# First stage of a transformer-layer kernel: weight loads issued beside the first x tiles, without holds between the DMA queues, and the order of work rewritten

### What does this kernel compute?

```python
def _layernorm(x, axis=-1, eps=1e-5):
    m = jnp.mean(x, axis=axis, keepdims=True)
    v = jnp.var(x, axis=axis, keepdims=True)
    return (x - m) / jnp.sqrt(v + eps)
...
        q = jnp.einsum('bim,ghmd->bghid', x, w_aq)
        k = jnp.einsum('bim,gmd->bgid', x, w_ak)
        v = jnp.einsum('bim,gmd->bgid', x, w_av)
        q = _rope(q)
        k = _rope(k)
        qk_mult = jnp.asarray(D_HEAD ** (-0.25), dtype=x.dtype)
        s = jnp.einsum('bghid,bgjd->bghij', q * qk_mult, k * qk_mult)
...
        p = jax.nn.softmax(s, axis=-1)
        o = jnp.einsum('bghij,bgjd->bghid', p, v)
        r = jnp.einsum('bghid,ghdm->bim', o, w_ao)
...
        gate = _qlinear(x, wq_gate, s_gate)
        gate = jax.nn.silu(gate)
        up = _qlinear(x, wq_up, s_up)
        return _qlinear(gate * up, wq_down, s_down)
...
    x = x + _L0_attn_ref(_layernorm(x, axis=-1), L0_attn_w_aq, L0_attn_w_ak, L0_attn_w_av, L0_attn_w_ao)
    x = x + _L0_ffn_ref(_layernorm(x, axis=-1), L0_ffn_wq_gate, L0_ffn_s_gate, L0_ffn_wq_up, L0_ffn_s_up, L0_ffn_wq_down, L0_ffn_s_down)
```

### Which lines change?

The three waits of the x queue for weights (value weight 3, key weights 0 and 2) are taken out, and so is the wait of the weight queue in front of key weight 2. The weight queue now starts when the second quarter of tile 0 is there, where it waited for tile 4. The list of the first stage is rewritten: the first tiles and value-weight pieces alternate, and behind them come tile, transposes, a tile of values and a group of keys in turn. The steps are the same in number and kind.

```diff
--- before.py
+++ after.py
@@ -38,87 +38,85 @@
 def stage_a(T, K, V, W, Q, N, S, A, X):
 
     S(0)
+    A(0)
+    T(0)
+    W(0, 0)
     S(1)
-    A(0)
-    S(2)
-    T(0)
-    S(3)
     A(1)
-    A(2)
     T(1)
-    A(3)
-    S(4)
-    T(2)
-    T(3)
-    W(0, 0)
     W(1, 0)
-    W(2, 0)
-    S(5)
-    W(3, 0)
-    S(6)
-    A(4)
     W(0, 1)
     W(1, 1)
-    A(5)
+    S(2)
+    A(2)
+    T(2)
+    W(2, 0)
     W(2, 1)
-    T(4)
-    W(3, 1)
-    W(0, 2)
-    W(1, 2)
-    W(2, 2)
-    W(3, 2)
+    for t in range(3):
+        W(t, 2)
+    S(3)
+    A(3)
+    T(3)
+    for i in range(3):
+        W(3, i)
+    S(4)
     V(0)
+    A(4)
     V(1)
-    S(7)
     V(2)
     V(3)
+    T(4)
+    S(5)
     V(4)
+    A(5)
+    K(0, 0)
     T(5)
+    S(6)
+    V(5)
     A(6)
-    K(0, 0)
     K(0, 1)
     T(6)
+    S(7)
+    V(6)
+    A(7)
+    K(0, 2)
+    T(7)
     S(8)
-    A(7)
-    V(5)
-    V(6)
-    T(7)
-    K(0, 2)
-    S(9)
+    V(7)
     A(8)
     K(0, 3)
+    S(9)
+    T(8)
+    K(1, 0)
+    A(9)
+    V(8)
     S(10)
+    T(9)
+    K(1, 1)
+    A(10)
+    V(9)
     S(11)
-    T(8)
+    T(10)
+    K(1, 2)
+    A(11)
+    V(10)
     S(12)
-    A(9)
-    K(1, 0)
+    T(11)
+    K(1, 3)
+    A(12)
+    V(11)
     S(13)
-    V(7)
-    T(9)
-    A(10)
-    V(8)
-    A(11)
-    K(1, 1)
-    A(12)
-    T(10)
-    V(9)
-    K(1, 2)
+    T(12)
+    K(2, 0)
     A(13)
-    T(11)
     S(14)
-    S(15)
-    V(10)
-    K(1, 3)
-    T(12)
-    A(14)
-    K(2, 0)
-    A(15)
-    V(11)
     T(13)
     K(2, 1)
+    A(14)
+    S(15)
     T(14)
     K(2, 2)
+    A(15)
     T(15)
     K(2, 3)
     K(3, 0)
@@ -348,14 +346,11 @@
         y.dma_start(mask.ap(), dmask).then_inc(const_in, 16)
         for t in range(2, 6):
             x_load(t)
-        y.wait_ge(wv_in[3], 16)
         x_load(6)
         x_load(7)
-        y.wait_ge(wk_in[0], 16)
         y.dma_start(cosT[0].ap()[:, 0:512], dcos[:, 0:512]).then_inc(tab_in, 16)
         y.dma_start(sinT[0].ap()[:, 0:512], dsin[:, 0:512]).then_inc(tab_in, 16)
         x_load(8)
-        y.wait_ge(wk_in[2], 16)
         x_load(9)
         x_load(10)
         y.dma_start(cosT[0].ap()[:, 512:1024], dcos[:, 512:1024]).then_inc(tab2_in, 16)
@@ -398,12 +393,10 @@
             y.wait_ge(o_out[t], 16 * 4)
 
     def gpsimd(q):
-        q.wait_ge(x_in[4], 16)
+        q.wait_ge(x0_in[1], 16)
         for i in range(4):
             q.dma_start(wv[i].ap(), dwv[i]).then_inc(wv_in[i], 16)
         for g in range(G):
-            if g == 2:
-                q.wait_ge(x_in[1], 32)
             q.dma_start(wk[g].ap(), dwk[g]).then_inc(wk_in[g], 16)
         q.wait_ge(xln_done, NT)
         for h in range(3):
```

### What did one profiled run look like?

One profiled execution on the slowest core, in us unless ns is written; L12 is line 12 of the kernel. 1 busy time (PEld: TensorE's weight loads), 2 busy tenths in 40 slices (PEclk: granted clock), 3 DMA queues, 4 the chain that ended last, 5 costly groups with the idle time before them and its releaser, 6 DMA issues.

```text
span 1388.3 us, 22345 instructions; the slowest of 8 cores (1383.4 to 1388.3 us)
## 1 busy us (share of the span) xinstructions
PE 1348.3 (97%) x7504; PEld 665.4 (48%) x7504; DVE 849.9 (61%) x1501; ACT 594.1 (43%) x694; POOL 125.0 (9%) x208
## 2 busy tenths in 40 slices
PE   2999999999999998999999999999999999999998
PEld 1455466666654443444444444444444444444443
DVE  5488577777774355887787878777787213031313
ACT  5575277777772344555545455544544000000000
POOL 1000021221110000000000000000001000000000
PEclk9999999999999998999999999999999999999999
DMA  7962133334125435444455444444455649485751
GB/s 209 231 233 46 31 62 62 62 64 80 27 45 169 176 129 118 85 82 83 90 91 92 91 88 82 83 84 91 91 92 106 142 75 201 77 186 90 163 112 64
DMA packets 40862, 145.27 MB, mean 105 GB/s; under 512 B 5040, under 2 KB 5168, under 8 KB 36656
## 3 DMA queue, kind: packets, MB, share of 16 engines
q0 software_dynamic: 24768, 90.19, 36.8%
q1 hardware_dynamic: 15984, 53.66, 12.2%
HBM read 217.23 MB, written 16.78 MB: 169 GB/s over the span
## 4 chain that ended last, share of the span: by engine, by line
PE 96%; DMA 2%; ACT 1%; DVE 0%; issue 0%; SPq 0%; ACTq 0%; DVEq 0%; POOLq 0%
PE ps L697 38%; PE ps L737 22%; PE ps L534 8%; PE ps L649 8%; PE ps L595 5%; PE ps L567 4%; PE ps L496 4%; PE ps L483 4%; DMA a_xst<-x_kv 1%; PE ps L459 1%; DMA a_wv<-w_v 1%; PE ps L664 1%; PE ps L549 1%; PE ps L606 0%; ACT a_PT L836 0%
## 5 line engine op out<-in xcount | busy, mean ns | idle before, releaser
L697 PE MATMUL ps<-c_x2T,d_ws 128*128 128x512 bf16 x1408 | 320.1, 380 | 1.4 <-ACT c_x2T L861 1.4
L737 PE MATMUL ps<-e_wd,d_gu 128*128 128x512 bf16 x1408 | 304.1, 379 | 0.0
L697 PE MATMUL ps<-d_xs,d_ws 128*128 128x512 bf16 x1056 | 243.3, 380 | 0.0
L697 PEld LDWEIGHTS ps<-c_x2T,d_ws 128*128 128x128 bf16 x1408 | 138.0, 98 | 168.5 <-issue 3.3
L737 PEld LDWEIGHTS ps<-e_wd,d_gu 128*128 128x128 bf16 x1408 | 137.8, 98 | 166.1
L847 ACT ACTIVATE d_ws<-d_ws,s_zpv 128x2048 bf16<-128x2048 bf16 x88 | 171.3, 1994 | 90.5 <-DMA d_ws<-w_gu 90.5
L836 ACT ACTIVATE a_PT<-ps,s_nbq 128x1024 bf16<-128x1024 f32 (+1 forms) x192 | 169.4, 904 | 45.7 <-PE ps L567 26.2
L697 PEld LDWEIGHTS ps<-d_xs,d_ws 128*128 128x128 bf16 x1056 | 103.6, 98 | 125.6 <-issue 1.9
L1158 DVE TENSOR_SCALAR e_wd<-e_wd 128x2048 bf16<-128x2048 bf16 x44 | 30.3, 694 | 196.6 <-DMA e_wd<-w_d 192.5
L1114 DVE TENSOR_TENSOR d_ws<-d_ws 128x1024 bf16<-128x1024 bf16 x220 | 138.1, 687 | 15.9 <-ACT d_ws L847 15.9
L534 PE MATMUL ps<-a_xlT,a_wq 128*128 128x512 bf16 x512 | 134.8, 379 | 0.6 <-DVE s_qmx L1001 0.5
(11 more groups left out here) (83 smaller groups left out, 1154.5 us busy)
## 6 DMA issues: line engine op xcount, KB each, us to landing
d_ws<-w_gu POOLq DMA_DIRECT2D x88, 512.0 KB, 7.2
e_wd<-w_d POOLq DMA_DIRECT2D x44, 512.0 KB, 5.3
a_xst<-x_kv SPq DMA_DIRECT2D x15, 1024.0 KB, 10.0
a_wq<-w_q POOLq DMA_DIRECT2D x16, 512.0 KB, 6.2
a_wo<-w_o POOLq DMA_DIRECT2D x16, 512.0 KB, 8.3
c_xo<-x_kv SPq DMA_DIRECT2D x8, 1024.0 KB, 6.9
r_buf<-c_rt SPq DMA_DIRECT2D x8, 1024.0 KB, 4.7
e_rsl<-r_buf SPq DMA_DIRECT2D x32, 256.0 KB, 7.1
```

What stands on the lines that cost most here:

```text
L697: mm = e.matmul(bank(m_bank(q, k)), wset[q % 3].ap()[:, w0 + c * 128:w0 + (c + 1) * 128], moving[k](c), start=(c == 0), stop=(c == 7))
L737: return e.matmul(bank(DBANK[t]), guT[hc].ap()[:, t * 128:(t + 1) * 128], wd[i % 5].ap()[:, hh * 512:(hh + 1) * 512], start=(hc == 0), sto ...
```

### How fast was the old version?

| | |
|---|---|
| time, median of 3 runs | 1389.34 us (1389.16 to 1389.63) |
| span of the profiled execution, slowest core | 1388.3 us |
| spans of the eight cores | 1383.4 to 1388.3 us |
| TensorE matmul busy | 1348.3 us (97%) |
| VectorE busy | 849.9 us (61%) |
| ScalarE busy | 594.1 us (43%) |
| chain that ended last | TensorE 96%, DMA 2%, ScalarE 1% |
| TensorE busy, 0 to 85 us | 58.73 us |
| DMA share and rate, 0 to 85 us | 0.86, 224 GB/s |

### What happened to the run time?

Change in run time: +3.8%.

The changed kernel took 1441.85 us (median of four runs, 1439.64 to 1442.92), the kernel before 1389.46 us in the same comparison: a ratio of 1.0376, with a 95% interval of 1.0363 to 1.0388, or 52 us more. The spans of the eight cores lie between 1429.0 and 1440.7 us. VectorE and ScalarE are as busy as before (849.8 and 593.7 us); TensorE is busier for the same 7504 matmuls (1364.4 us instead of 1348.3). From here on the time of a kernel is its ratio to the kernel before times 1389.46 us, and runs in which half of the cores were slowed are left out of the ratios.

A forecast was written before the change was run, and what follows sets the result against it. The start of stage A was taken to bound the kernel. Tile 3's transposes at 44 us, 3 us past break-even at 41, plus about 1 us for key weights and constants, gave plus 4 us: 1393.3 us, range 1386.5 to 1402.

The forecast's parts named there:

- No slack follows: Behind tile 4's values TensorE hardly ever idles, so the kernel's time moves with the moment they are done (53.45 us before).
- The sum: Start of stage A: tile 3's transposes at 44 us against break-even at 41, 3 us late, about 1 us more: plus 4.
- Slow matmuls: Some slow first matmuls, included in the 12 us from tile 3's transposes to the last value of tile 4.
- The start of tile 3: Tile 3's transposes start 6.9 us after its landing: 40 to 48 us, taken as 44, against 30.11 before.
- The DMA term: Weights take DMA time from tiles 1 to 3, so tile 3's transposes start at 44 us, 3 us past break-even.
- two ways in which the queues could share the DMA engines: Loads up to tile 3: shared evenly 22 us, start at 40; packet by packet 30 us, start at 48.
- The constants: Needed by the first transpose but queued behind tile 1; with key weights delaying tiles 4 to 7, about 1 us more.
- The gain of the moved value matmuls: 36 of 80 value matmuls move ahead of tile 3's transposes: 8 us less behind them, about 12 us left.

### Why was the prediction wrong?

The prediction was right that the kernel would be slower, and wrong on how much: it said 4 us, and 52 us were lost.

**The main cause is the place of the layer norm's steps in the new list.** Every engine works through the one list in sequence. The new one puts the statistics of the next tile (VectorE) and its scaling (ScalarE) behind steps on the current tile that wait for TensorE; before, they stood ahead of those steps. So TensorE had to wait until the next tile had been scaled: 26.8 us in 15 places, where the kernel before had 3.6 us behind its first tile. With only these two kinds of steps moved ahead, and TensorE's own sequence and the queues left as changed, the kernel took 1408.4 us instead of 1441.9, so they hold 33 of the 52 us. With only the scaling moved ahead it took 1444.9 us: the statistics have to run ahead as well. (Moving the statistics alone wasn't tried.) One tile of the changed kernel, in ScalarE's timeline:

```profile
83.92 0.59 ACT L795 CAST a_VT<-ps 128x512 bf16<-128x512 f32 x1 [3.96 <-PE ps L489]
84.40 0.30 ACT L761 ACTIVATE s_rst<-s_mv,s_epsv 128x1 f32<-128x1 f32 x1
...
85.53 2.09 ACT L774 ACTIVATE a_xln<-a_xst,s_rst 128x2048 bf16<-128x2048 f32 x1
...
88.57 1.93 ACT L782 COPY a_xlT<-ps 128x1024 bf16<-128x1024 bf16 x2 [0.47 <-PE ps L452]
```

TensorE ends the values of a tile at about 83.8 us; only then can ScalarE copy them, compute the scale (0.8 us) and scale the next tile (85.53 to 87.62 us). TensorE has ended its keys at 87.3 and starts the next transposes at 87.87. A tile like this one loses 0.6 us to the scaling; it is the first four (9.2 us) and above all the last three (11.7 us) that lose much. The Trainium skill, "PSUM — Partial Sum Buffer", section "Engine vs sequencer instructions", says that the queues of ScalarE and VectorE are strict FIFO. The trace agrees: with the scaling alone moved ahead, ScalarE stood 44.3 us in ten places for statistics, and the copy of a tile's values that TensorE had ended at about 80.8 us started only behind such a wait and the scaling, at 84.40 us.

**"No slack follows" was taken to mean that the rest stays as dense as it was.** This is the step that failed most. The sum compared both kernels where tile 4's values are done and carried that difference to the end. At that point the changed kernel was 19.7 us late (73.12 against 53.45); at the first query projection 52.2 us. The 32.5 us between them lie in the part of the list that was rewritten just as much and was not costed, the keys and values from tile 5 on. There the diff shows A(6), the scaling of tile 6, behind V(5), the values of tile 5, and S(6), its statistics, behind the keys K(0, 0). Of the 32.5 us, 17.6 are waits for a scaled tile, 5.5 waits for copies of transposed tiles and 9.7 slower matmuls, less 0.2 of idle time before. More than half of it, about 18 us, falls on the last three tiles: the new list puts a group of keys alone between their transposes, with the scaling of the next tile behind it, so TensorE waits 3.89 us for each, and the keys that follow take 5.3 to 5.4 us instead of 3.6.

Ahead of that point the sum missed too. It had tile 3's transposes start at 44 us and 12 us from there to the last value of tile 4, 56 us in all; measured were 50.93 and 22.2 us. The next paragraphs take these terms up.

**Slow matmuls were counted once, at the start.** They cost 16.0 us up to the first query projection: 135.81 us of TensorE for the matmuls that took 119.79. With the statistics and scaling ahead they took 122.64, so most of it comes with the gaps. TensorE's weight loads, one to each key matmul, at 158 us of the changed kernel, behind an idle 3.89 us:

```profile
157.96 0.15 PEld L476 LDWEIGHTS ps<-a_xlT,a_wk 128*128 128x128 bf16 x1 [0.28 <-issue]
158.39 0.15 PEld L476 LDWEIGHTS ps<-a_xlT,a_wk 128*128 128x128 bf16 x1 [0.28 <-issue]
```

They start 0.43 us apart, and a matmul of 512 columns in 0.43 us is the 1.2 GHz level; where TensorE runs without gaps 16 of them take 3.45 us, 0.216 us each, the 2.4 GHz level. The granted clock over the stage points the same way, 0.92 against 1.00; from tile 3's transposes to the last value of tile 4 it is 0.69. The Trainium skill, "TensorE: Matmul & The Clock Gate", section "HAM oscillation — how this bites in real kernels", describes bursts of matmuls between waits that start slow again and again. Not every burst is slow here: the values at 80.21 us, behind 1.82 us of idle time, took 3.61 us, the fast pace.

**The start of tile 3 was reckoned from its landing.** The forecast added 6.9 us from landing to transposes, as if a tile's statistics began when it lands. In the new list they begin only behind VectorE's copy of the tile before, which waits for its transposes, so each of the first tiles takes about 9 us in series: the transposes of tiles 1, 2 and 3 start at 33.33, 42.51 and 50.93 us. The forecast had 44 us for tile 3, by the DMA, against 50.93 measured. After its first tile VectorE never waited for an x tile to land.

**The DMA term was sized about right, and then hidden.** The prediction gave tile 3 a start of 40 to 48 us, by two ways in which the queues could share the DMA engines. With the queues alone changed it was 44.93 us, tile 2 landed 12.9 us later than before, and the kernel was 16 us slower. But in the new order the same queues cost about 1 us: with the order alone changed, the kernel took 1440.3 us, against 1441.9 with both. The late x tiles fall into time that the new order loses in any case. The 1 us is also a net: with the constants put first, so that the first transposes start as early as with the old queues, the kernel took 1433.0 us. So in the new order the earlier weights save about 7 us and the late constants cost 9. The Trainium skill, "DMA: Bandwidth & Descriptors", section "Queues, rings and completion order", says that each DMA engine goes round-robin between its queues packet by packet; the delay of tile 2 is in keeping with it, but no run here tells that from an even sharing of time.

**The constants were given about 1 us together with the later tiles, and cost 9.** The mask, a constant of 64 KB that stands behind tile 1 in its queue, landed 10.2 us after its issue in the kernel before, 19.2 us in the changed one and 3.1 us when put first (each on the slowest core). TensorE's first transposes moved from 15.23 to 24.12 us, and with the constants first the kernel was 9 us faster than the changed one (1433.0 against 1441.9). The wait isn't the same on every core: in the changed kernel the mask landed 12.0 to 20.0 us after its issue (before: 8.9 to 10.4), and the time is that of the slowest core.

**The gain of the moved value matmuls never came.** The forecast moved 36 of the 80 ahead of tile 3's transposes and left 12 us from there to the last value of tile 4. They did run ahead, but that stretch took 22.2 us (50.93 to 73.12), hardly less than the 23.3 us before: TensorE idled 4.9 us in it, and its 76 matmuls took 17.3 us, where the same ones took 11.9 with the statistics and scaling ahead. Each group of value matmuls of the first four tiles waits about 1 us for the copy of the tile just transposed, and the values of tiles 4 to 7 wait 1.8 to 2.2 us each. These waits stay (7.5 + 5.1 us) with the statistics and scaling ahead. Of the 19 us that such a kernel still loses against the kernel before, the trace of its slowest core gives 10.5 us to the later first transposes (25.7 against 15.2), 7.0 us to those copies (12.6 against 5.6), 2.9 us to slower matmuls (122.64 against 119.79) and 0.9 us to the scaled tile (4.5 against 3.6), less 1.7 us of waiting for weights. With the old queues put back it took 1407.5 us, about 1 us less: in place of the mask, TensorE then waits 14.8 us for the first value weights with one tile transposed, where the kernel before used that time for four. The cores show that this is again a net. With the changed queues, the four whose mask came in time took 1394.4 to 1397.6 us and the slowest 1408.7; with the old queues all lay between 1402.0 and 1406.0. A kernel with the steps ahead and the constants first wasn't run, so whether all cores then come near 1396 us is open. Splitting values from the transposes of their own tile wasn't tested by itself.

### What carries over to other kernels?

Where several engines walk one list, read it once for each engine: what makes the next tile ready (statistics, scaling, copies) must stand ahead of what waits for the busiest engine, for every tile and on every engine of that chain, or the list becomes a chain in series. A forecast for a rewritten order has to be followed to the end of the list, with one round of each pattern in it; here the pattern of the last three tiles cost more than the steady one ahead of it, and gaps can slow the matmuls behind them too. Small constants that the first step needs go ahead of the large loads of their queue. And where the time is that of the slowest core, look at the other cores as well: a difference of 1 us hid a gain of about 8 us on some of them and a late constant on others.

### What did the runs show of the hardware?

Even a 64 KB load can land 3.1, 10.2 or 19.2 us after its issue, by what stands ahead of it in its queue and what runs beside it; within one execution it landed 12.0 us after its issue on one core and 20.0 on another. And the slow matmuls show in the spacing of instructions where the granted clock doesn't always: between 20 and 40 us of the changed kernel the row says 1.00,

```profile
20.00:40.00 20.00, 9.45 (x46) 5.07 (x47) 6.98 (x14) 5.62 (x9) 0.00 (x0) 1.00 1.01 255
```

while the four value matmuls at 27.04 us take 1.86 us. At the fast pace four take about 1.0 us (three steps of 0.216 us and the last one's 0.379).
